# A gated mixture-of-experts block with per-position cross product: the program written out chunk by chunk, its opening rebuilt in two pairs of tiles, the low parts of t moved to GpSimd, and the end in two halves

## The chip, the cores and the metric

The kernel runs on one core of one Trainium2 chip. The metric is the time of the kernel on the device in microseconds (us); the median of three runs of the kernel before is 265.57 us (264.99 to 266.82). Engines go by the profile's names: PE is TensorE's matmul, PEld its weight load, DVE VectorE, ACT ScalarE, POOL GpSimd, SP SyncE.

## The reference, cut to what matters

The input x holds 32 sequences of 128 positions with 128 features. First each position's normalized vector is multiplied with one of 32 context matrices, chosen by position; then a second normalization goes into a router (15 experts, the best three kept with their softmax weights) and into 16 two-layer networks of width 128, the 16th being a shared one without a gate.

```python
x = x + tanh(g_xattn[0]) * einsum('bsd,sod->bso', layernorm(x), ctx_1024[itok])
xt = layernorm(x)
shared = relu(xt @ sW1 + sb1) @ sW2 + sb2
probs = softmax(xt @ router_W + router_b)          # 15 experts
cw = probs where among the top 3, else 0
h = relu(einsum('nd,edh->neh', xt, eW1) + eb1)
routed = einsum('ned,ne->nd', einsum('neh,ehd->ned', h, eW2) + eb2, cw)
x = x + tanh(g_ffn[0]) * (shared + routed)
```

## The kernel before

The 4096 tokens are cut in 8 chunks of 512 (16 positions of 32 sequences, four tiles of 128 tokens). In a chunk the 16 networks (u = 0 is the shared one) are gone through in 16 steps. Step u makes z(u), the first product, in three matmuls of 512 columns (high part by high part, low part of x by high part of w, and high by low: `product`, lines 441 to 443) into one of four PSUM banks. DVE's `scale` (lines 978, 989) turns z into t with the bias and the gate, ACT (line 755) copies the high part t_hi, and t_lo = t - t_hi is made on DVE for u = 1, 5, 9, 13 (line 998) and on POOL for the other twelve (line 426). `second`, three matmuls again, adds t(u) into `y_bank`; it runs LAG = 5 steps behind, so that step 4 of a chunk holds `second` of network 15 of the chunk before, then `finish_y` (line 574, the bias term of y), and `second` of network 0 of this chunk comes in step 5, once ACT has copied `y_bank` out into `y_sb` (`copy_y`, line 731). There is one `y_bank`.

Beside these steps the next chunks are prepared, by two tables that name the step in which each part is issued. Table A works for the chunk after next: `norm1`, `transpose1` (PE, line 453), `copy1` (ACT copies xnT out of `flip_bank`, line 700), `cross` (16 small products, line 470), `add` and `stats2` on DVE, `rsqrt2` on POOL (line 390, a power, with the sum var + eps on DVE, lines 853 and 1009), `shift2`, `norm2`. Table B works for the next chunk: `transpose2`, `hi`, `lo`, `router` (eight small products), `logits` (DVE), `exps` (ACT), `choose` (three DVE steps for the gates), `transpose3`, `copy3`. All engines go through their own instructions in order; where two parts are named for one step, B's come first, then A's, then y's.

```python
A_USUAL = dict(norm1=0, transpose1=3, copy1=3, cross=4, add=5, stats2=7, rsqrt2=9, shift2=10, norm2=10)
B_USUAL = dict(transpose2=0, hi=0, lo=1, router=3, logits=4, exps=4, choose=5, transpose3=9, copy3=8)
Y_COPY, Y_TRANSPOSE, Y_ADD = LAG - 1, 6, 7
```

SP issues the transfers: 16 context matrices for each chunk (`gather`, line 273), the gates to DRAM (line 281) and back, spread over all partitions, in four groups of 2, 4, 4 and 5 experts (line 302), and the stores (line 310). In the function `beside` the store of chunk c-1 stands ahead of the gates of chunk c+1. Chunks 1 to 4 are a loop of two rounds with two chunks in it; the others are written out.

The opening transposes the context matrices (line 591), makes chunk 0's cross product (line 483) in one piece of four tiles, adds it (line 876), normalizes, transposes (line 495), splits x into x_hi and x_lo, and then has the router, the gates and their transposes (line 525). Only then does z(0,0) start. The gates of the first six experts of chunk 0 are spread by PE (`spread_directly`, line 568) and copied by ACT (`copy_spread`, line 739), one after the other. The offsets (`offsets`, line 616: 16 products with one column) are made while that chain waits on other engines. The statistics of the first normalization of chunks 3 to 7 are all made in chunk 0.

Of the kernel before, what the change touches and what calls it, by code (L numbers as in the profile page):

```python
# [27 lines left out]
def held(eng, name, value):

    if isinstance(value, int):  # L30
        return value
    reg = eng.alloc_register(name)
    eng.reg_mov(reg, value)
    return reg


def before(chunk, n=1):
    return (chunk[0], chunk[1] - n)


def after(chunk):
    return (chunk[0], chunk[1] + 1)


def gated_moe_block(nc, x, itok, ctx_w, g_xattn, g_ffn, router_W, router_b, sW1, sb1, sW2, sb2,
                    eW1, eb1, eW2, eb2, out):

# [18 lines left out]
    NCHUNK = S // POS  # L66
    P = 128
    H = sW1.shape[1]
    assert D == P and H == P and NB == 32 and NCHUNK % 2 == 0
# [16 lines left out]
    A_FIRST = dict(norm1=2, transpose1=5, copy1=5, cross=6, add=7, stats2=8, rsqrt2=10, shift2=11, norm2=11)  # L86
    B_FIRST = dict(shift2=0, transpose2=2, hi=1, lo=2, router=4, logits=4, exps=4, choose=5, transpose3=9, copy3=8)

    Y_COPY, Y_TRANSPOSE, Y_ADD = LAG - 1, 6, 7

    def plan(c, left=NCHUNK):

        A, B = (A_FIRST, B_FIRST) if c[1] == 0 else (A_USUAL, B_USUAL)
        return [(after(c), B)] * (left > 1) + [(after(after(c)), A)] * (left > 2)

    CTX_LOADS = 4

# [13 lines left out]
    DIRECT_AT = [0, 0, 1, 2, 3, 4]  # L111
# [3 lines left out]
    DVE_LO = [1, 5, 9, 13]  # L115
    POOL_LO = [u for u in range(NE) if u not in DVE_LO]

    def lo_count(chunk, u, mine):

        return count(chunk, len(mine), len([v for v in mine if v <= u]))  # L120

    ctx = ExitStack()
    with ctx:
# [6 lines left out]
        def sem(name):  # L130
# [3 lines left out]

# [24 lines left out]
        bn1, mean_var1 = sb("bn1", [P, NTILE, 6]), sb("mean_var1", [P, NTILE, 2])  # L159
        var_eps1, rstd1, shift1 = sb("var_eps1", [P, NTILE]), sb("rstd1", [P, NTILE]), sb("shift1", [P, NTILE])  # L160
        bn2, mean_var2 = sb("bn2", [P, TILES, 6]), sb("mean_var2", [P, TILES, 2])
        var_eps2, rstd2, shift2 = sb("var_eps2", [P, TILES]), sb("rstd2", [P, TILES]), sb("shift2", [P, TILES])
        minus_half = sb("minus_half", [P, NTILE])
# [19 lines left out]

        early = gates_all[:, :, :].rearrange("p e c -> p (e c)")
        ctx_raw = early[:, 0:NMAT * P].rearrange("p (m d) -> p m d", m=NMAT)
# [4 lines left out]
        w1_raw = early[:, NMAT * P:NMAT * P + NE * H].rearrange("p (e h) -> p e h", e=NE)  # L190
# [6 lines left out]
        direct_bank = [y_bank, att_bank]  # L197


        idx_loaded, scales_loaded, biases_loaded, w1_loaded, w2_loaded, router_loaded, gates_written = (sem(n) for n in  # L200
            ("idx_loaded", "scales_loaded", "biases_loaded", "w1_loaded", "w2_loaded", "router_loaded",
             "gates_written"))
        ctx_loaded = [sem(f"ctx_loaded{n}") for n in range(CTX_LOADS)]
        x_loaded = [sem("x_first_loaded"), sem("x_second_loaded"), sem("x_rest_loaded")]
        ctx_gathered = [sem(f"ctx_gathered{p}") for p in range(2)]
# [964 lines left out]
```

## Time and profile before

| what | us |
|---|---|
| median of three runs (lowest, highest) | 265.57 (264.99, 266.82) |
| span of the profiled execution | 264.0 |
| median less that span | 1.6 |
| PE busy in the span | 237.7 |
| DVE, POOL, ACT busy | 198.2, 150.5, 135.6 |

The profile's span is the profiled execution's own time from its first instruction to its last; the measured time holds what lies around it too. All starts in the rows are counted from the beginning of the span. A busy PE is one that has a matmul in its pipeline: each matmul of 512 columns is shown as 0.39 us long, but the next one starts 0.23 us after it, so spacings are read from starts.

### The profile page before, as it was taken

Reading aid. Unit: us, or ns where it says so; the run is one execution under the profiler, and the core shown is the slowest. Engines: PE = TensorE matmul, PEld = TensorE weight load, DVE = VectorE, ACT = ScalarE, POOL = GpSimd, SP = SyncE. Lnnn points to the kernel's source line nnn. Section 1 sums busy time; section 2 is a strip of 40 time slices with the busy share of each in tenths; the row PEclk is TensorE's granted clock in tenths of the full one; section 3 lists DMA queues with packets and bytes.
Section 4 is the critical chain, followed back from the end, with each engine's and each line's share of the span. In section 5 each row is a group of like instructions: output and inputs, shape, how many; then the busy total and the mean of one; then the engine's idle time right before and its main releaser. Section 6 shows DMA issues by size and latency. Waiting matters only on the chain.

```text
span 264.0 us, 5117 instructions
## 1 busy us (share of the span) xinstructions
PE 237.7 (90%) x1297; PEld 191.5 (73%) x1297; DVE 198.2 (75%) x556; ACT 135.6 (51%) x259; POOL 150.5 (57%) x128
## 2 busy tenths in 40 slices
PE   0886559897999999999999999999999989999992
PEld 0786547665877888788878887888888868887881
DVE  4356885999996988698859976997698868766641
ACT  1454407834565377537752775277537544444430
POOL 5106332656765468546853685369547855675760
PEclk9998555997999999999999999999999999999999
DMA  6999923930993069706960696059406911770101
GB/s 169 240 273 227 212 81 95 322 108 13 344 312 94 12 188 351 258 12 192 363 235 9 175 369 245 8 171 367 176 15 206 357 66 44 260 338 2 41 1 40
DMA packets 32423, 46.14 MB, mean 175 GB/s; under 512 B 3833, under 2 KB 26394, under 8 KB 29458
## 3 DMA queue, kind: packets, MB, share of 16 engines
q1 hardware_dynamic: 32016, 45.77, 55.2%
q10 hardware_dynamic: 386, 0.13, 0.3%
q8 instruction: 8, 0.13, 0.2%
q14 instruction: 13, 0.11, 0.1%
HBM read 36.21 MB, written 2.34 MB: 146 GB/s over the span
## 4 chain that ended last, share of the span: by engine, by line
PE 59%; DVE 14%; POOL 7%; issue 7%; SPq 5%; ACT 4%; DMA 2%; ACTq 0%; DVEq 0%; POOLq 0%
PE y_bank L441 9%; PE z L441 9%; PE y_bank L442 9%; PE y_bank L443 8%; PE z L443 8%; PE z L442 8%; POOL t_lo L426 6%; DVE t_all L989 2%; PE att_bank L470 2%; ACT xn L686 2%; SPq L317 2%; DVE bn L842 2%; DMA x_sb<-in_x 2%; DVE shift L858 1%; PE flip_bank L495 1%
## 5 line engine op out<-in xcount | busy, mean ns | idle before, releaser
L426 POOL TENSOR_TENSOR t_lo<-t_all,t_hi 128x512 fp32r<-128x512 f32 x96 | 125.6, 1316 | 76.4 <-ACT t_hi L755 67.4
L755 ACT ACTIVATE t_hi<-t_all 128x512 fp32r<-128x512 f32 x128 | 79.4, 628 | 91.7 <-DVE t_all L989 81.9
L989 DVE SCALAR_TENSOR_TENSOR t_all<-z,neg_b1T,gates_all 128x512 f32<-128x512 f32 x120 | 87.6, 745 | 26.1 <-PE z L443 22.5
L441 PE MATMUL z<-x_hi,w_hi 128*128 128x512 f32 x128 | 54.9, 429 | 0.0
L441 PE MATMUL y_bank<-t_hi,w_hi 128*128 128x512 f32 x128 | 51.8, 404 | 1.3 <-ACT y_sb L731 1.3
L443 PE MATMUL z<-x_hi,w_lo 128*128 128x512 f32 x128 | 51.5, 402 | 0.0
L442 PE MATMUL y_bank<-t_lo,w_hi 128*128 128x512 f32 x128 | 51.1, 399 | 0.0
L442 PE MATMUL z<-x_lo,w_hi 128*128 128x512 f32 x128 | 51.0, 399 | 0.0
L443 PE MATMUL y_bank<-t_hi,w_lo 128*128 128x512 f32 x128 | 50.8, 397 | 0.0
L998 DVE TENSOR_TENSOR t_lo<-t_all,t_hi 128x512 fp32r<-128x512 f32 x32 | 25.7, 802 | 7.1 <-ACT t_hi L755 6.9
L390 POOL TENSOR_TENSOR rstd<-var_eps,minus_half 128x4 f32<-128x4 f32 x16 | 17.1, 1066 | 24.4 <-DVE var_eps L853 14.5
L441 PEld LDWEIGHTS y_bank<-t_hi,w_hi 128*128 128x128 f32 x128 | 24.1, 188 | 8.7 <-ACT y_sb L731 2.1
L686 ACT ACTIVATE xn<-x_sb,shift,rstd 128x128 f32<-128x128 f32 (+1 forms) x64 | 27.4, 483 | 4.7 <-DVE shift L858 4.7
L443 PEld LDWEIGHTS z<-x_hi,w_lo 128*128 128x128 f32 x128 | 24.6, 192 | 6.1
L441 PEld LDWEIGHTS z<-x_hi,w_hi 128*128 128x128 f32 x128 | 24.7, 193 | 5.6 <-issue 1.0
L443 PEld LDWEIGHTS y_bank<-t_hi,w_lo 128*128 128x128 f32 x128 | 24.3, 190 | 5.9
L442 PEld LDWEIGHTS y_bank<-t_lo,w_hi 128*128 128x128 f32 x128 | 24.4, 190 | 5.5
L442 PEld LDWEIGHTS z<-x_lo,w_hi 128*128 128x128 f32 x128 | 24.8, 194 | 4.2
L591 PE MATMUL z<-ident,gates_all 128*128 128x128 f32 x32 | 7.0, 398 | 7.7 <-DMA gates_all<-in_ctx 7.7
L591 PEld LDWEIGHTS z<-ident,gates_all 128*128 128x128 f32 x32 | 6.0, 212 | 8.3 <-issue 6.6
L961 DVE SCALAR_TENSOR_TENSOR out_sb<-small_bank,scales,x_sb 128x512 f32<-128x512 f32 x8 | 5.9, 741 | 5.1 <-PE small_bank L582 5.0
L511 PE MATMUL small_bank<-router_parts,x_hi 128*128 128x32 f32 x32 | 7.6, 263 | 2.3 <-ACT x_hi L708 1.5
(102 smaller groups left out, 243.1 us busy)
## 6 DMA issues: line engine op xcount, KB each, us to landing
gates_all<-gates_scratch SPq DMA_DIRECT2D x15, 1024.0 KB, 7.3
gates_all<-gates_scratch SPq DMA_DIRECT2D x8, 1280.0 KB, 7.4
ctx_of_pos<-ctxT SPq DMA_DIRECT2D x112, 64.0 KB, 4.9
gates_all<-gates_scratch SPq DMA_DIRECT2D x7, 512.0 KB, 4.3
gates_all<-in_ctx SPq DMA_DIRECT2D x4, 512.0 KB, 8.1
out_dram<-out_sb SPq DMA_DIRECT2D x32, 64.0 KB, 1.7
x_sb<-in_x SPq DMA_DIRECT2D x4, 384.0 KB, 9.2
gates_all<-in_L_ffn_eW SPq DMA_DIRECT2D x1, 960.0 KB, 6.4
```

The costliest lines, as they stand in the source:

```text
L390: pool.tensor_tensor(rstd, veps, minus_half[:, 0:veps.shape[-1]], ALU.pow).then_inc(rsd, 1)
L426: pool.tensor_tensor(t_lo[n][:, :], t[n], t_hi[n][:, :].bitcast(F32), ALU.subtract).then_inc(t_lo_made_pool, 1)
L441: nc.tensor.matmul(ps_out, wh, xh, start=start, stop=False)
L442: nc.tensor.matmul(ps_out, wh, xl, start=False, stop=False)
L443: return nc.tensor.matmul(ps_out, wl, xh, start=False, stop=stop)
L511: nc.tensor.matmul(small_bank[:, i * 2 * NE:(i + 1) * 2 * NE], x2_hi[p][:, sl], router_parts[:, :, :].rearrange("p h e -> p (h e)"), start ...
L591: mm = nc.tensor.transpose(z[m % Z_BANKS][:, i * P:(i + 1) * P], ctx_raw[:, m * TILES + i, :], ident[:, :])
L686: last = nc.scalar.activation(dst[:, i, :], x_sb[:, at, :].rearrange("p a d -> p (a d)"), ACT.Identity, bias=nmr[:, own], scale=rstd[:, own])
L755: nc.scalar.activation(t_hi[n][:, :], t[n], ACT.Copy).then_inc(t_hi_made, 1)
L961: nc.vector.scalar_tensor_tensor(out_sb[p][:, :, :].rearrange("p i d -> p (i d)"), small_bank[:, :], scales[:, 1:2], x_of(c), ALU.mult, AL ...
L989: nc.vector.scalar_tensor_tensor(t[n], z[u % Z_BANKS][:, :], neg_b1T[:, u:u + 1], gates_all[:, u - 1, :], ALU.max, ALU.mult).then_inc(t_re ...
L998: nc.vector.tensor_tensor(t_lo[n][:, :], t[n], t_hi[n][:, :].bitcast(F32), ALU.subtract).then_inc(t_lo_made_dve, 1)
```

## The change

All chunks are written out, and the loop and its registers are gone. Four things move.

1. The opening. The context loads take whole rows of 4 KB for a partition; x is loaded chunk by chunk, chunks 4 to 7 after the first gather of chunk 2 (16 DMAs in SP's queue). The norms of chunks 0 and 1 (first) and of chunk 0 (second) are done on DVE, and chunk 0's cross product, add, statistics, power, norm, transposes and x_hi, x_lo go in two halves of two tiles. PE issues z(0,0) around the router and z(0,1) to z(0,4) after it, then the offsets, and then the transposes of the gates. The low parts of the weights are split between POOL and DVE in small pieces.
2. All low parts of t are made on POOL, except networks 11, 13 and 15 of the last chunk (DVE). The sum var + eps goes from DVE to POOL too, ahead of each power.
3. The tables. The usual A table moves by one to three steps, and the transposes and the sum of y move from steps 6 and 7 to 10 and 11. The statistics of the first normalization are made two chunks ahead, step by step (LATE). In a product of `second` the low part of t comes last.
4. The end. `second` of network 15 comes after `finish_y`; y is copied, transposed, added and stored in two halves, the second one from ACT's queue.

ACT, chunks 3 to 5, steps 4 and 5. Before (x_hi is the next chunk's, xnT that of the chunk after next):

```order
L755 ACTIVATE t_hi<-t_all 128x512
L697 REGISTER_ALU
L700 ACTIVATE xnT<-flip_bank 128x512
L752 REGISTER_ALU
L755 ACTIVATE t_hi<-t_all 128x512
L712 ACTIVATE exps_sb<-logits 128x60
L728 REGISTER_ALU
L731 ACTIVATE y_sb<-y_bank 128x512
```

and in the changed kernel:

```order
L766 ACTIVATE t_hi<-t_all 128x512 x3
L725 ACTIVATE exps_sb<-logits 128x60
L708 ACTIVATE xnT<-flip_bank 128x512
L751 ACTIVATE y_sb<-y_bank 128x512
L766 ACTIVATE t_hi<-t_all 128x512 x4
```

The copy of xnT has moved from step 3 to step 4, between the exponentials and the copy of y.

PE in the same place, from the end of `second` of network 15. Before:

```order
L443 MATMUL y_bank<-t_hi,w_lo 128x512
L574 MATMUL y_bank<-gatesT_parts,off_rows 128x512
L458 REGISTER_ALU
L470 MATMUL att_bank<-ctx_of_pos,xnT 32x128 x16
L538 REGISTER_ALU
L441 MATMUL z<-x_hi,w_hi 128x512
L442 MATMUL z<-x_lo,w_hi 128x512
L443 MATMUL z<-x_hi,w_lo 128x512
L553 REGISTER_ALU
L441 MATMUL y_bank<-t_hi,w_hi 128x512
```

and in the changed kernel:

```order
L577 MATMUL y_bank<-gatesT_parts,off_rows 128x512
L432 MATMUL flip_bank<-ident,xn 128x128 x4
L533 MATMUL z<-x_hi,w_hi 128x512
L534 MATMUL z<-x_lo,w_hi 128x512
L535 MATMUL z<-x_hi,w_lo 128x512
L559 MATMUL y_bank<-t_hi,w_hi 128x512
```

Between `finish_y` and z(5) four transposes stand now, where the 16 products of `cross` stood.

PE in the opening of the changed kernel, from the last product of z(0,4) on:

```order
L535 MATMUL z<-x_hi,w_lo 128x512
L602 MATMUL small_bank<-biasT,w_raw 128x1 x16
L513 MATMUL flip_bank<-ident,gates_tok 112x128 x4
L559 MATMUL y_bank<-t_hi,w_hi 128x512
L560 MATMUL y_bank<-t_hi,w_lo 128x512
L561 MATMUL y_bank<-t_lo,w_hi 128x512
L571 MATMUL flip_bank<-gatesT_parts,selector 128x512
L460 MATMUL att_bank<-ctx_of_pos,xnT 32x128 x16
L571 MATMUL flip_bank<-gatesT_parts,selector 128x512 x5
L533 MATMUL z<-x_hi,w_hi 128x512
```

The 16 offset products (L602) stand ahead of the transposes of the gates, and z(0,5), the last row, stands behind all six spreads; before, the z products were dealt out between the spreads.

The diff, cut to its core:

```diff
-    A_USUAL = dict(norm1=0, transpose1=3, copy1=3, cross=4, add=5, stats2=7, rsqrt2=9, shift2=10, norm2=10)
+    A_USUAL = dict(shift1=0, norm1=0, transpose1=4, copy1=4, cross=6, add=8, stats2=9, rsqrt2=11, shift2=12, norm2=12)
     B_USUAL = dict(transpose2=0, hi=0, lo=1, router=3, logits=4, exps=4, choose=5, transpose3=9, copy3=8)
-    Y_COPY, Y_TRANSPOSE, Y_ADD = LAG - 1, 6, 7
+    Y_COPY, Y_TRANSPOSE, Y_ADD = LAG - 1, 10, 11
...
-    DVE_LO = [1, 5, 9, 13]
-    POOL_LO = [u for u in range(NE) if u not in DVE_LO]
+    def dve_lo(c):
+        return [11, 13, 15] if c == LAST else []
...
+            def rsqrt2(c):
+                pool.wait_ge(ln2_mean_var, c)
...
+                pool.tensor_scalar(var_eps2[:, :], mean_var2[:, :, 1], EPS, None, ALU.add).then_inc(ln2_var_eps, 1)
+                pool.wait_ge(ln2_var_eps, c)
+                pool.tensor_tensor(rstd2[:, :], var_eps2[:, :], minus_half[:, :], ALU.pow).then_inc(ln2_rstd, 1)
...
+            first_of_all()
+            for u in range(1, 5):
+                first(0, u)
+            offsets()
+            transpose_gates(0)
+            second(0, 0)
+            spread_directly(0)
+            cross(1)
+            spread_directly(1)
...
+            for c in range(NCHUNK):
+                if c + 3 < NCHUNK:
+                    gather(c + 3, range(0, POS // 2))
+                if c > 0:
+                    store(c - 1)
+                if c + 1 < NCHUNK:
+                    write_gates(c + 1)
+                    spread_gates(c + 1, range(0, len(GROUP) - 1))
...
+            for u in range(NE - LAG, NE - 1):
+                second(LAST, u)
+            finish_y(LAST)
+            second(LAST, NE - 1, last=True)
+            transpose_y_last(0)
+            transpose_y_last(1)
```

## Rows read from the trace of the kernel before

**Rows 1.** The page, part 1: busy us (share of the span) xinstructions of each engine.

```profile
PE 237.7 (90%) x1297; PEld 191.5 (73%) x1297; DVE 198.2 (75%) x556; ACT 135.6 (51%) x259; POOL 150.5 (57%) x128
```

**Rows 2.** Stages: from:to, us, busy of PE, PEld, DVE, ACT, POOL, PEclk, DMA share, GB/s.

```profile
24.81:39.59 14.78, 9.17 (x67) 7.97 (x66) 12.40 (x43) 4.04 (x8) 6.21 (x4) 0.50 0.68 155
...
49.58:71.60 22.02, 19.51 (x109) 14.97 (x108) 21.30 (x87) 10.16 (x21) 14.43 (x13) 0.92 0.51 161
71.60:98.94 27.34, 27.02 (x155) 21.34 (x153) 23.23 (x61) 15.67 (x31) 16.64 (x14) 1.00 0.51 160
98.94:125.43 26.49, 26.49 (x154) 21.36 (x153) 21.60 (x57) 15.57 (x32) 16.99 (x14) 1.00 0.62 204
...
204.88:230.79 25.91, 25.03 (x118) 20.21 (x117) 19.96 (x48) 12.92 (x23) 17.30 (x14) 1.00 0.51 178
```

**Rows 3.** Timeline of chunk 2 at step 4: start us, us, engine, line, tiles, count.

```profile
107.66 0.39 PE L574 MATMUL y_bank<-gatesT_parts,off_rows 80*128 80x512 f32 x1
...
107.98 1.08 PE L470 MATMUL att_bank<-ctx_of_pos,xnT 128*32 128x128 f32 x32
...
109.08 0.58 ACT L731 ACTIVATE y_sb<-y_bank 128x512 f32<-128x512 f32 x1
...
109.79 0.49 PE L441 MATMUL y_bank<-t_hi,w_hi 128*128 128x512 f32 x1
```

**Rows 4.** Timeline of chunk 6 at step 4, which has no cross product.

```profile
211.73 0.48 PE L441 MATMUL z<-x_hi,w_hi 128*128 128x512 f32 x1
...
213.43 0.40 PE L441 MATMUL z<-x_hi,w_hi 128*128 128x512 f32 x1
...
214.37 0.25 ACT L712 ACTIVATE exps_sb<-logits 128x60 f32<-128x60 f32 x1 [0.25 <-DVE logits L910]
214.53 0.58 ACT L731 ACTIVATE y_sb<-y_bank 128x512 f32<-128x512 f32 x1
...
215.16 0.50 PE L441 MATMUL y_bank<-t_hi,w_hi 128*128 128x512 f32 x1 [0.88 <-ACT y_sb L731]
```

**Rows 5.** Timeline of the SP queue in chunk 2.

```profile
117.42 1.92 SPq L310 DMA_DIRECT2D out_dram<-out_sb  x4
...
121.08 1.47 SPq L302 DMA_DIRECT2D gates_all<-gates_scratch  x3
```

**Rows 6.** Timeline of the opening.

```profile
16.38 3.83 PE L483 MATMUL att_bank<-ctxT,t_all 128*128 x32 [0.79 <-ACT t_all L800]
...
21.92 0.75 DVE L876 SCALAR_TENSOR_TENSOR x_sb<-att_bank,scales,x_sb 128x512 f32<-128x512 f32 x1
...
24.34 1.01 POOL L390 TENSOR_TENSOR rstd<-var_eps,minus_half 128x4 f32<-128x4 f32 x1 [2.59 <-DVE var_eps L1009]
...
24.77 3.37 PE L616 MATMUL z<-biasT,w_raw 128*128 128x1 f32 x16
...
25.39 2.30 DVE L858 SCALAR_TENSOR_TENSOR shift<-mean_var,rstd 128x4 f32<-128x4 f32 x1 [1.12 <-POOL rstd L390]
...
30.63 0.60 ACT L708 ACTIVATE x_hi<-flip_bank 128x512 fp32r<-128x512 f32 x1 [1.27 <-PE flip_bank L495]
...
38.84 1.10 PE L525 MATMUL flip_bank<-ident,gates_tok 128*112 128x128 f32 x4 [2.78 <-DVE gates_tok L951]
```

**Rows 7.** The chain that ended last: a z matmul at either clock.

```profile
40.37 0.43 PE z L442
...
86.32 0.24 PE z L442
```

**Rows 8.** The page, part 5: the low parts of t on GpSimd and on VectorE.

```profile
L426 POOL TENSOR_TENSOR t_lo<-t_all,t_hi 128x512 fp32r<-128x512 f32 x96 | 125.6, 1316 | 76.4 <-ACT t_hi L755 67.4
...
L998 DVE TENSOR_TENSOR t_lo<-t_all,t_hi 128x512 fp32r<-128x512 f32 x32 | 25.7, 802 | 7.1 <-ACT t_hi L755 6.9
```

**Rows 9.** Timeline of the opening: a GpSimd operation without a power.

```profile
1.54 0.21 POOL L374 TENSOR_TENSOR selector<-ident 80x16 fp32r<-80x16 f32 x1
```

**Rows 10.** Timeline of the end: the store.

```profile
260.48 1.72 SPq L310 DMA_DIRECT2D out_dram<-out_sb  x4
```

More of the change, by code:

```diff
@@ L429, in _ @@
-            experts((0, 0), plan((0, 0)))
-            with pool.Fori(0, LOOPS) as k:
-                for r in (1, 2):
-                    experts((k, r), plan((k, r)))
-            for n, c in enumerate(TAIL):
-                experts(c, plan(c, len(TAIL) - n))
+            rsqrt_first(0)
+            rsqrt_first(1)
+            lo_w1(0)
+            lo_w1(1)
+            for n in range(len(W2_LO_POOL)):
+                lo_w2(n)
+            low(0, 0)
+            for n in range(2, len(W1_LO_POOL)):
+                lo_w1(n)
@@ L437, in _ @@
+            for c in range(NCHUNK):
+                for u in range(NE):
+                    for f, at_step in plan(c):
+                        if at_step.get("rsqrt1") == u:
+                            rsqrt1(f)
+                        if at_step.get("rsqrt2") == u:
+                            rsqrt2(f)
+                    if not on_dve(c, u) and (c > 0 or u > 0):
+                        low(c, u)
         @block.tensor
         def _(pe):
-            def product(ps_out, wh, wl, xh, xl, start, stop):
-                nc.tensor.matmul(ps_out, wh, xh, start=start, stop=False)
-                nc.tensor.matmul(ps_out, wh, xl, start=False, stop=False)
-                return nc.tensor.matmul(ps_out, wl, xh, start=False, stop=stop)
@@ L658, in experts @@
-                    if u == Y_TRANSPOSE and c[1] > 0:
-                        transpose_y(before(c), after(c) if left > 1 else c)
-            experts((0, 0), plan((0, 0)))
-            with pe.Fori(0, LOOPS) as k:
-                for r in (1, 2):
-                    experts((k, r), plan((k, r)))
-            for n, c in enumerate(TAIL):
-                experts(c, plan(c, len(TAIL) - n), len(TAIL) - n)
-            for u in range(NE - LAG, NE):
-                second(c, u)
-            finish_y(c)
@@ new lines, in _ @@
+            act.wait_ge(scales_loaded, 32)
+            nc.scalar.activation(scales[:, :], scales_in[:, :], ACT.Tanh).then_inc(scales_ready, 1)
+            copy_ctx(0)
+            copy_ctx(2)
+            act.wait_ge(xn_transposed, 1)
+            act.wait_ge(zeros_set, 1)
+            for q in range(Q):
+                own = slice(32 * q, 32 * q + 32)
+                src = flip_bank[:, :].rearrange("p (i t) -> p i t", i=TILES)[:, :, own]
+                last = nc.scalar.activation(xnT_first[:, :, q, own], src, ACT.Copy)
@@ L828, in _ @@
-            with act.Fori(0, LOOPS) as k:
-                for r in (1, 2):
-                    experts((k, r), plan((k, r)))
-            for n, c in enumerate(TAIL):
-                experts(c, plan(c, len(TAIL) - n))
-            copy_y(c)
+                    if u == Y_COPY and c > 0:
+                        copy_y(c - 1)
+            act.wait_ge(y_done, LAST + 1)
+            act.wait_ge(y_transposed, LAST)
+            for half in range(2):
+                own = slice(half * HALF, half * HALF + HALF)
+                nc.scalar.activation(y_sb[:, own], y_bank[:, own], ACT.Copy).then_inc(y_copied, 1)
```

1240 lines of the change are left out of this document (643 added, 597 removed).

## The prediction

> **What bounds the kernel now.** I read the page's busy row first: PE has work in its pipeline for 237.7 of 264 us, the others far less [rows 1]. Then the table by stage. From the first z matmul of chunk 2 on, PE is busy without a break, 26.49 us for a chunk; chunk 1 takes 27.34, and chunk 6, which has no cross product, 25.91 of which PE is busy 25.03 [rows 2]. So from 71.60 us on every microsecond that PE waits more is paid in full, and every relief of DVE or POOL there is worth nothing. Before 71.60 PE is not full: it is busy 9.17 of 14.78 us ahead of the first z, at a granted clock of 0.50, which is its lower level of 1.2 GHz, and 19.51 of 22.02 us in the latter part of chunk 0 [rows 2]. A gain can come from there, from PE's few waits and from the end. Then I read one step of the timeline, step 4, where y leaves its only bank.
>
> **Step 4: the copy of y (my main term).** In chunk 2 `finish_y` starts at 107.66; the cross product follows at 107.98 and keeps PE for about 1 us; meanwhile ACT starts the copy of y at 109.08, takes 0.58, and the first `second` of the chunk starts at 109.79 [rows 3]. The copy is just in time, because the cross product lies over it. Chunk 6 shows the same step without a cross product: z(4) starts at 211.73, z(5) 1.70 us later, the exponentials 2.64 and the copy of y 2.80 us after z(4); `second` starts 3.43 us after z(4), and PE has stood idle for 0.88 us with ACT as its releaser [rows 4]. The changed tables move the cross product to step 6, put PE's transposes of xn in its place, and put ACT's copy of xnT between exponentials and copy of y. Worked on chunk 6's row: the copy of y starts at 2.80 + 0.58 (the xnT copy has the shape of the y copy) = 3.38 after z(4), ends at 3.96, `second` can start at about 4.0. PE is ready at 1.70 + 0.5 (four transposes; the gates' four took 1.10 at half clock [rows 6]) + three matmuls of 0.24 [rows 7] = 2.9. Stall 1.1 us. It falls in chunks 2 to 5, which follow the usual A table (in chunk 2 the router's products stand there too, but they also delay the exponentials, and the difference stays): 4 x 1.1 = **+4.4 us**. Chunks 6 and 7 have no A part and keep the stall they have: 0. Bounds: 0 if ACT gets through earlier, 2 us a chunk if the logits, on which the exponentials wait, come later. Chunk 1 has the split of x_hi in the place of the xnT copy, the same price, with less after it: 0.7.
>
> **Gates come later.** SP goes through its queue in order, and the store of chunk c-1 stands ahead of the gates of c+1. The store starts at 117.42, 18.5 us into the chunk, and the spreads at 121.08 [rows 5]. The sum for the store moves from step 7 to step 11, about 4.5 us of chunk later, so the first spread starts some 26.5 us into the chunk instead of 22.1. A chunk will last 27.6, and network 1, the first that needs a gate, comes 2.8 us after that, at 30.4: the spread has 3.9 us to land, near the edge. I take nothing for chunks 2 to 5, up to 1 us each as the upper bound, and 0.5 in chunk 1, whose gates stand behind 16 DMAs of x as well. With the 0.7 above chunk 1 pays **+1.2 us**.
>
> **POOL and DVE.** Sixteen low parts of 1.32 [rows 8] are 21.1 us a chunk. Two powers of 1.01 [rows 6] come on top, and two sums whose price on POOL the trace doesn't show: at least 0.21, a small operation without a power [rows 9], at most 1.01, the power; I take 0.21, since four elements a lane are to be added. So 23.5 us, at most 25.2, against a chunk of 26.5: POOL follows, and since `second` runs five steps behind z, delays of 1 to 2 us are absorbed. DVE is rid of four subtractions a chunk and gets statistics spread over all chunks in return; it isn't on the path after 71.6. Both: 0. In the opening a shift of four elements a lane took DVE 2.30 us, because POOL was subtracting weights [rows 6]; where POOL is almost always subtracting, such a wait can meet each small DVE operation between SBUF tiles. By the Trainium skill, SBUF (State Buffer), Who interferes with whom, VectorE and GpSimd hold their common port for whole instructions, and a VectorE operation with two SBUF inputs waits while GpSimd reads; that rule speaks against this change, and the 2.30 agrees with it.
>
> **The opening.** Before, the cross product of chunk 0 starts at 16.38 and takes 3.83, its sum starts at 21.92, x_hi at 30.63 [rows 6]. Its start stays near 16.5, since the same eight groups of transposes stand ahead of it. With halves the first sum needs only 1.9 of it, but stands behind chunk 1's norm on DVE, which waits for a power: about 19.9. Then half a sum (0.4), half the statistics, a power (1.01 and its sum), a norm; the second half's statistics follow, its own power, norm, transposes and copy, together some 6.5 us: x_hi complete near 26.4 instead of 31.2. Now PE: five z of three matmuls and the router (1.7) at 0.43 a matmul [rows 7] would be 8.2 us; with the clock back at full for about the last third, near 6.9: 33.3. Now the offsets, which lay in PE's idle time, stand on its path: 16 pieces took 3.37, 32 are there, at least 3.9 at full clock: 37.2, and with the transposes of the gates 38.2. That row ended at 39.94 before [rows 6]. So nearly five microseconds of the shorter chain shrink to 1.7. From there z(0,5) waits for the ladder of spreads and copies, one PE matmul and one ACT copy for each of six experts: it took from 39.94 to 49.58 before, and the ladder, with a copy of weights and a cross product inside, takes about 10.1 now: 48.3. The z products that were issued ahead save nothing there, as PE waited on the ladder anyway; with them gone PE idles, and the clock is likely to be low when z(0,5) starts. The rest of chunk 0: 11 steps of six matmuls at 0.235 = 15.5, router, cross product and three sets of transposes 3.5, about 2.3 for the low clock, about 1.0 for norms that come late: 22.3, against 22.02. z(1,0) at 70.6 instead of 71.6: **-1.0 us**. Bounds: the clock stays full and the ladder is short: 62.5 (-9); offsets and the start of z(0,5) at half clock throughout: 74.5 (+3).
>
> **The end.** The last sum ends at 260.45 and the store takes 1.72 to issue [rows 10]. Halves let the first half's store go out earlier and the second from another queue: **-0.4**, between 0 and -1.
>
> **Sum.** -1.0 + 1.2 + 4.4 - 0.4 = +4.2 us, a span of 268.2. The median of the runs lies 1.6 above the span of the profiled execution; the shift is carried over: 265.6 + 4.2 = **269.8 us**, 1.6% slower.
>
> **Rivals.**
> *The opening wins (the other side).* One mechanism: PE's clock is at full through z(0,0) to z(0,4), and the ladder starts by 35. Price: z(1,0) at 62.5, so -9.1 + 1.2 + 4.4 - 0.4 = -3.9: 261.7. It decides (faster by 1%) once z(1,0) starts before 63.7. For it: five z really are out of the way, and chunk 0's DVE is relieved of statistics (21.30 busy of 22.02 [rows 2]). Against: the clock was at 0.50 in just this stretch while PE was busy for 62% of it [rows 2], and there PE has no more work at first than before.
> *The copy of y is hidden.* DVE without subtractions delivers logits earlier, ACT follows, no stall: -1.0 + 0.5 - 0.4 = -0.9: 264.7, no change that can be told. Against: in chunk 6 `scale` already follows z(4) at once, and the stall is there.
> *The gates come late.* The spread gates miss network 1 or 3 by a microsecond in each chunk, the logits slip too: +1 x 5: 274.8.
> *DVE blocked by POOL.* Six small operations a chunk, each waiting up to 1.3 us: DVE 21.60 [rows 2] less four subtractions of 0.80 [rows 8], with about 1.1 of statistics and 7.8 of waits: 27.3 us for a chunk, over PE's 26.5; six chunks, +0.8 each: 274.6. This is the Trainium skill's rule on the common port carried to its end. For it, the 2.30; against it, most of DVE's work reads PSUM, and scale lies on it undisturbed.
>
> **Chances.** The forecast 0.42 (its own range 266.5 to 272.5), the opening wins 0.17, the copy hidden 0.20, gates late 0.14, DVE blocked 0.07. The other cases lie at 261.7 to 274.8; the range takes their centres in and leaves out their outer halves, about 2 in 10: 261.5 to 275.0. About 1% either way can't be told from no change. Faster: the second case and a little, 0.18. Within 1% (262.9 to 268.2): the hidden copy and the low end of the forecast, 0.27. Slower: 0.55.
>
> **What would show it.** Right: a PE wait on ACT's y_sb of about 1.1 us in each of chunks 2 to 5 and chunks of 27.6 us; offsets between z(0,4) and the transposes of the gates; z(1,0) near 70.6; POOL busy 23 to 24 us a chunk. Wrong: chunks of 26.5 or less; z(1,0) before 65; DVE operations of over 1 us in number, with PE waiting for t.

## The result and the profile after

The changed kernel takes 280.49 us (median of 4, 279.79 to 282.3) against 266.07 us of the kernel before in the same session: a ratio of 1.054, 95% interval 1.048 to 1.059. It is slower, as forecast, but by 14.4 us and not by 4.2, and outside the range. The profiled execution has a span of 280.3 us against 264.0; it is the longest of the four, whose spans go down to 277.8. The page's busy row of the changed kernel, the answer to [rows 1]:

```profile
PE 241.8 (86%) x1297; PEld 191.2 (68%) x1297; DVE 185.2 (66%) x526; ACT 132.2 (47%) x250; POOL 190.2 (68%) x183
```

PE runs the same 1297 matmuls, but its share has fallen from 90% to 86%: it is busy for 4.1 us more and idle for 12.2 us more, so most of the loss is waiting. VectorE gave away 13 us and GpSimd took 40. The stages of the changed kernel answer to [rows 2] (from:to, us, busy of PE, PEld, DVE, ACT, POOL, PEclk, DMA share, GB/s). The first four lines run from the first z to z(0,5), the next to z(1,0), the last three from one chunk's first `second` product to the next one's, for chunks 1, 2 and 3:

```profile
26.72:33.60 6.88, 6.88 (x20) 5.74 (x21) 5.34 (x27) 2.71 (x4) 4.43 (x6) 0.51 0.33 92
33.60:34.40 0.80, 0.80 (x6) 0.63 (x5) 0.77 (x2) 0.00 (x0) 0.80 (x2) 1.00 0.53 144
34.40:38.70 4.30, 4.30 (x34) 4.30 (x33) 1.67 (x3) 0.00 (x0) 1.63 (x3) 0.79 0.09 27
38.70:50.12 11.42, 7.80 (x47) 4.53 (x46) 6.21 (x20) 7.15 (x12) 2.44 (x3) 0.65 0.64 209
50.12:73.00 22.88, 20.32 (x117) 15.69 (x116) 16.65 (x52) 12.30 (x24) 16.17 (x15) 0.92 0.43 118
...
83.33:115.73 32.40, 28.36 (x165) 22.49 (x165) 24.93 (x70) 17.92 (x37) 24.78 (x22) 1.00 0.57 183
115.73:145.78 30.05, 28.31 (x154) 22.31 (x154) 21.48 (x61) 15.54 (x31) 22.85 (x20) 0.95 0.52 168
145.78:174.44 28.66, 26.93 (x154) 21.25 (x154) 21.41 (x61) 15.46 (x31) 22.86 (x20) 1.00 0.61 199
```

Two things are to be seen. The first `second` product of chunk 1 starts at 83.33 here and at 83.29 before, so the opening won nothing, though its z started at 26.72 instead of 39.59. And a steady chunk lasts 28.66 us in which PE is busy for 26.93: the loss lies behind 83 us. From there on the distances from chunk to chunk were 26.5, 26.6, 26.5, 26.5, 25.8 and 24.1 us, and are 32.4, 30.1, 28.7, 28.7, 27.3 and 25.3, a sum of 16.4 us more. (Chunk 2's line has the granted clock at 0.95: PE ran at the lower level from 115.4 to 118.8, around the wait of this chunk's step 4. It was busy for 28.31 us there and for 26.93 in chunk 3, so the clock costs 1.4 us in this execution.)

What PE waited for, in order of size, from the table of waits after 40 us (engine, line, releaser: us in total, times, longest):

```profile
PE y_bank L559 <- ACT y_sb L751: 9.6, 7, 1.5
...
PE flip_bank L571 <- ACT gates_all L758: 3.5, 4, 1.5
...
PE flip_bank L432 <- ACT xn L687: 3.1, 2, 1.7
...
PE flip_bank L480 <- ACT xn L699: 1.7, 2, 1.1
```

The copy of y is first, in all seven chunks. By the single waits in the trace it is 1.03 us ahead of chunk 1's first `second` product (none before), 1.47 to 1.49 ahead of those of chunks 2 to 5 (none before), 1.10 in chunk 6 (0.88 before) and 1.55 in chunk 7 (0.38 before): 8.3 us more. Step 4 of chunk 3 in the timeline answers to [rows 3] and [rows 4]:

```profile
141.29 0.48 PE L533 MATMUL z<-x_hi,w_hi 128*128 128x512 f32 x1
...
142.76 0.40 PE L577 MATMUL y_bank<-gatesT_parts,off_rows 80*128 80x512 f32 x1
...
143.00 0.60 PE L432 MATMUL flip_bank<-ident,xn 128*128 128x128 f32 x4
...
143.44 0.22 DVE L966 TENSOR_REDUCE logit_max<-logits 128x4 f32<-128x60 f32 x1
...
143.69 0.78 DVE L968 TENSOR_TENSOR logits<-logits,logit_max 128x60 f32<-128x60 f32 x1
...
144.50 0.25 ACT L725 ACTIVATE exps_sb<-logits 128x60 f32<-128x60 f32 x1 [0.81 <-DVE logits L968]
144.66 0.58 ACT L708 ACTIVATE xnT<-flip_bank 128x512 f32<-128x512 f32 x1
145.14 0.59 ACT L751 ACTIVATE y_sb<-y_bank 128x512 f32<-128x512 f32 x1
...
145.78 0.50 PE L559 MATMUL y_bank<-t_hi,w_hi 128*128 128x512 f32 x1 [1.49 <-ACT y_sb L751]
```

y was complete at about 143.0. ACT could have copied it from 143.7 on, when it had made t_hi; in its order of issue two pieces stand ahead, and the first of them waits for VectorE. The subtraction on 60 elements a lane took 0.78 us, where the maximum just ahead of it, over as many, took 0.22, and so did this subtraction before. GpSimd was making a low part of t when it came, and the subtraction is the one of the four logits operations with two inputs in SBUF. So the exponentials start 3.21 us after z(4) and not 2.64.

The shifts, small operations of VectorE that follow a power on GpSimd, show the same, in part 5 of the page:

```profile
L864 DVE SCALAR_TENSOR_TENSOR shift<-mean_var,rstd 128x4 f32<-128x4 f32 x6 | 7.5, 1256 | 6.8 <-POOL rstd L347 6.8
L940 DVE SCALAR_TENSOR_TENSOR shift<-mean_var,rstd 128x4 f32<-128x4 f32 x7 | 8.2, 1167 | 5.5 <-POOL rstd L364 5.5
```

Four elements a lane take 1.2 us on average, and before them VectorE stands idle for the power, which queues behind low parts on GpSimd. In the kernel before, the shifts and the subtraction take (duration in ns, shortest/median/longest):

```profile
L858 DVE SCALAR_TENSOR_TENSOR shift<-mean_var,rstd x16: 143/157/2300, 9.2 to 201.2; 128x4 f32<-128x4 f32 x16
L910 DVE TENSOR_TENSOR logits<-logits,logit_max x8: 220/221/269, 35.3 to 214.1; 128x60 f32<-128x60 f32 x8
```

The timeline shows how a shift gets so long. GpSimd goes on to its next low part as soon as the power is made, and the shift lasts until that low part of about 1.28 us is done:

```profile
136.72 1.04 POOL L347 TENSOR_TENSOR rstd<-var_eps,minus_half 128x4 f32<-128x4 f32 x1
137.73 2.56 POOL L383 TENSOR_TENSOR t_lo<-t_all,t_hi 128x512 fp32r<-128x512 f32 x2
137.79 1.25 DVE L864 SCALAR_TENSOR_TENSOR shift<-mean_var,rstd 128x4 f32<-128x4 f32 x1 [1.81 <-POOL rstd L347]
```

Chunk 7 has neither exponentials nor a copy of xn in step 4, and yet PE waits there for the copy of y. VectorE waits for the gates that SP spreads, so t, its high part and the copy of y behind it come late on ACT:

```profile
250.61 1.41 DVE L1038 SCALAR_TENSOR_TENSOR t_all<-z,neg_b1T,gates_all 128x512 f32<-128x512 f32 x2 [2.90 <-DMA gates_all<-gates_scratch]
...
255.04 0.58 ACT L751 ACTIVATE y_sb<-y_bank 128x512 f32<-128x512 f32 x1
```

Last, the opening, in the timeline:

```profile
26.72 0.80 PE L541 MATMUL z<-x_hi,w_hi 128*128 128x512 f32 x1 [0.47 <-ACT x_hi L714]
...
34.33 4.45 PE L602 MATMUL small_bank<-biasT,w_raw 128*128 128x1 f32 x32
...
35.42 0.69 DVE L1007 TENSOR_TENSOR gates_tok<-gates_tok 128x60 fp32r<-128x60 f32 x1
...
38.65 1.08 PE L513 MATMUL flip_bank<-ident,gates_tok 128*112 128x128 f32 x4
...
41.11 0.77 PE L571 MATMUL flip_bank<-gatesT_parts,selector 80*128 80x512 f32 x1
```

The order of events is the forecast's, each later than it said: x_hi complete at 26.7 (26.4), the five z done near 34.3 (33.3), 4.45 us of offsets (3.9) ahead of gates that were ready at 36.1, their transposes done at 39.7 (38.2), which is only 0.2 us ahead of the 39.94 of before.

### The profile page after: what moved, and what is told of

Its sections match the earlier page's. It is cut to its first block, busy times and chain, and to the rows that moved or that the text cites. A ratio compares the mean times of both kernels' runs of the same rounds, so it can differ in the third digit from the quotient of the medians.

```text
span 280.3 us, 4658 instructions
## 1 busy us (share of the span) xinstructions
PE 241.8 (86%) x1297; PEld 191.2 (68%) x1297; DVE 185.2 (66%) x526; ACT 132.2 (47%) x250; POOL 190.2 (68%) x183
## 4 chain that ended last, share of the span: by engine, by line
PE 63%; POOL 10%; issue 8%; DVE 7%; DMA 5%; ACT 3%; SPq 1%; DVEq 0%; POOLq 0%; ACTq 0%
PE y_bank L559 9%; PE z L533 9%; PE y_bank L560 8%; PE y_bank L561 8%; PE z L535 8%; PE z L534 8%; POOL t_lo L383 7%; PE att_bank L460 2%; DMA gates_all<-gates_scratch 2%; PE z L416 2%; DMA gates_all<-in_ctx 2%; PE small_bank L602 2%; ACT y_sb L751 1%; DVE logits L968 1%; PE small_bank L499 1%
## 5 line engine op out<-in xcount | busy, mean ns | idle before, releaser
L383 POOL TENSOR_TENSOR t_lo<-t_all,t_hi 128x512 fp32r<-128x512 f32 x125 | 159.7, 1292 | 60.8 <-ACT t_hi L766 58.9
L1038 DVE SCALAR_TENSOR_TENSOR t_all<-z,neg_b1T,gates_all 128x512 f32<-128x512 f32 x120 | 88.6, 744 | 54.1 <-PE z L535 33.7
L559 PE MATMUL y_bank<-t_hi,w_hi 128*128 128x512 f32 x128 | 52.5, 410 | 9.6 <-ACT y_sb L751 9.6
L560 PE MATMUL y_bank<-t_hi,w_lo 128*128 128x512 f32 x128 | 51.4, 401 | 0.0
L535 PEld LDWEIGHTS z<-x_hi,w_lo 128*128 128x128 f32 x127 | 24.7, 194 | 6.1
L699 ACT ACTIVATE xn<-x_sb,shift,rstd 128x128 f32<-128x128 f32 x28 | 12.2, 484 | 9.2 <-DVE shift L940 9.2
L687 ACT ACTIVATE xn<-x_sb,shift,rstd 128x128 f32<-128x128 f32 x24 | 10.5, 483 | 9.3 <-DVE shift L864 9.3
L416 PE MATMUL z<-ident,gates_all 128*128 128x128 f32 x32 | 6.3, 365 | 7.9 <-DMA gates_all<-in_ctx 7.9
L864 DVE SCALAR_TENSOR_TENSOR shift<-mean_var,rstd 128x4 f32<-128x4 f32 x6 | 7.5, 1256 | 6.8 <-POOL rstd L347 6.8
L940 DVE SCALAR_TENSOR_TENSOR shift<-mean_var,rstd 128x4 f32<-128x4 f32 x7 | 8.2, 1167 | 5.5 <-POOL rstd L364 5.5
L416 PEld LDWEIGHTS z<-ident,gates_all 128*128 128x128 f32 x32 | 5.3, 194 | 8.4 <-issue 7.8
L345 POOL TENSOR_SCALAR var_eps<-mean_var 128x4 f32<-128x4 f32 x8 | 1.8, 230 | 11.3 <-DVE mean_var L859 11.3
```

The source lines that it names most:

```text
L383: pool.tensor_tensor(t_lo[n][:, :], t[n], t_hi[n][:, :].bitcast(F32), ALU.subtract).then_inc(t_lo_made_pool, 1)
L416: mm = nc.tensor.transpose(z[m % Z_BANKS][:, i * P:(i + 1) * P], ctx_raw[:, n, j + i, :], ident[:, :])
L535: nc.tensor.matmul(zu, w1_lo[:, u, :], x2_hi[p][:, :], start=False, stop=True).then_inc(z_done, 1)
L559: nc.tensor.matmul(y_bank[:, :], w2_hi[:, u, :], t_hi[n][:, :], start=u == 0, stop=False)
L560: nc.tensor.matmul(y_bank[:, :], w2_lo[:, u, :], t_hi[n][:, :], start=False, stop=False)
L687: last = nc.scalar.activation(xn[:, i, :], x_sb[:, c * TILES + i, :], ACT.Identity, bias=shift1[:, i:i + 1], scale=rstd1[:, i:i + 1])
```

## The experiments

Each kernel is compared with the kernel before; the profiled span stands in brackets. "Distances" are those from a chunk's first `second` product to the next one's.

**e1: the copy of y ahead of everything else in step 4 of the changed kernel.**

```diff
                         hi_t(c, u)
+                    if u == Y_COPY and c > 0:
+                        copy_y(c - 1)
                     for f, at in plan(c):
...
-                    if u == Y_COPY and c > 0:
-                        copy_y(c - 1)
```

> The changed kernel with one edit: ACT copies y as the first part of step 4, ahead of the exponentials and of the copy of xnT. Theory 1 (the order on ACT at step 4 makes PE wait for y_sb): the seven waits of up to 1.9 us, 9.6 us by the profile, shrink to under 0.3 us each, and the time falls by 7 to 10 us, to about 272. Rival (PE was late anyway, because t and the norms come late behind GpSimd): the waits turn up at the next step instead, and the time falls by under 3 us.

Measured: 271.70 us, ratio 1.019 (1.013 to 1.025) [269.3]. One moved instruction takes back 8.8 of the 14.4 us. Its waits:

```profile
PE flip_bank L571 <- ACT gates_all L758: 3.5, 4, 1.4
...
PE y_bank L559 <- ACT y_sb L751: 1.3, 3, 0.5
```

The wait for y falls from 9.6 to 1.3 us, and the distances to 30.0, 27.0, 27.1, 27.1, 26.6 and 24.1. What is left against before sits in chunk 1 (3.5 us) and in about 0.6 us for each steady chunk. Chunk 7 gains 1.2 us of its wait too, though the edit leaves its order as it was: VectorE waited 1.52 us for the spread gates there instead of 2.90. So about 1.2 us of the 8.8 come in this roundabout way.

**e13: the copy of y between the two pieces**, behind the exponentials and ahead of the copy of xn.

```diff
+                        if u == Y_COPY and c > 0 and f == c + 1:
+                            copy_y(c - 1)
-                    if u == Y_COPY and c > 0:
+                    if u == Y_COPY and c == LAST:
                         copy_y(c - 1)
```

> The changed kernel with the copy of y in step 4 behind the exponentials and ahead of the copy of xn. It splits the wait of 1.65 us a chunk. Theory (each piece ahead of the copy of y costs its own length: the copy of xn 0.6 us, and the exponentials, which wait for logits that a low part on GpSimd holds up, the other 1.0 us): the wait falls to about 1.0 us a chunk and the time to about 276 us, midway between 280.5 (both ahead) and 271.7 (neither). Rival (the copy of xn is the piece that costs, since it waits for transposes that TensorE starts only after the step's y product): 272 to 273 us.

Measured: 278.81 us, ratio 1.050 (1.043 to 1.056) [276.2]. Step 4 of chunk 3 in its timeline:

```profile
142.64 0.25 ACT L725 ACTIVATE exps_sb<-logits 128x60 f32<-128x60 f32 x1 [0.81 <-DVE logits L970]
142.80 0.58 ACT L751 ACTIVATE y_sb<-y_bank 128x512 f32<-128x512 f32 x1
143.28 0.59 ACT L708 ACTIVATE xnT<-flip_bank 128x512 f32<-128x512 f32 x1
...
143.43 0.50 PE L559 MATMUL y_bank<-t_hi,w_hi 128*128 128x512 f32 x1 [0.98 <-ACT y_sb L751]
```

The wait is 0.98 instead of 1.49 us, so the copy of xn costs about its length and the exponentials the larger rest, which is the theory's split; the distances of chunks 3 and 4 fall by 0.5. The time fell by less than the 4.5 expected, 1.7 us by medians (4.1 by the spans, of which 1.4 are the clock of chunk 2); the seven waits sum to 6.8 instead of 9.6 us. The rival's 272 to 273 us is out.

**e3: the table alone.** The kernel before with the changed kernel's steps for table A.

```diff
-    A_USUAL = dict(norm1=0, transpose1=3, copy1=3, cross=4, add=5, stats2=7, rsqrt2=9, shift2=10, norm2=10)
+    A_USUAL = dict(norm1=0, transpose1=4, copy1=4, cross=6, add=8, stats2=9, rsqrt2=11, shift2=12, norm2=12)
```

> The kernel before with one edit: the usual A table of the changed kernel (transpose and copy of xn in step 4 instead of 3, cross product in 6 instead of 4, its sum, statistics, power and norm two to three steps later). Theory 1 (the order at step 4): a wait of 1.1 us for y_sb in each of the chunks 1 to 5 that use the table, 270 to 271 in all. Rival (the waits need the loaded GpSimd): under 0.3 us a chunk, no change that can be told.

Measured: 276.29 us, ratio 1.034 (1.028 to 1.039) [274.9]: one line of numbers makes seven tenths of the loss. Step 4 of chunk 2:

```profile
112.75 0.25 ACT L712 ACTIVATE exps_sb<-logits 128x60 f32<-128x60 f32 x1 [0.25 <-DVE logits L910]
112.91 0.58 ACT L700 ACTIVATE xnT<-flip_bank 128x512 f32<-128x512 f32 x1
113.39 0.59 ACT L731 ACTIVATE y_sb<-y_bank 128x512 f32<-128x512 f32 x1
...
114.11 0.50 PE L441 MATMUL y_bank<-t_hi,w_hi 128*128 128x512 f32 x1 [1.09 <-ACT y_sb L731]
```

Here the subtraction takes 0.22 us and the wait is 1.09 us, the forecast's 1.1. The 0.4 us on top in the changed kernel belong to the slower logits. The time is over 5 us above the 270 to 271 expected: the distances of chunks 2 to 5 grow by 1.5 to 1.8 us and not by 1.1, for which the next run has the reason, and chunk 1's by 3.3, with PE at its lower clock from 84.2 to 87.6. In step 4 of chunk 1 the wait was 1.96 us, as the subtraction took 1.02 us there, with as many low parts on GpSimd as before.

**e14: the same table with the copy of y first**, in the kernel before (the edits of e3 and e1 together).

> The kernel before with the changed kernel's table for the steady chunks, and the copy of y first in step 4. Theory (what the table costs, 9.7 us when it was changed alone, is the copy of y behind two pieces, and only 1 to 2 us is anything else): 266 to 268 us. Rival (the table itself, with its later cross matmul, addition and statistics, makes the loss by what is late behind it): 272 us or more.

Measured: 269.35 us, ratio 1.011 (1.006 to 1.015) [268.3], between theory and rival. Of the 10.2 us (276.29 less 266.07) some 7 are the order in step 4, and about 3 come from the table itself. Its table of waits says how:

```profile
PE att_bank L525 <- DVE x_sb L876: 3.1, 5, 1.7
```

With `cross` at 6 and the sum at 8, the transposes of the gates at 9, which use the same bank, wait for the sum. The 1.7 us are in chunk 0, where the kernel before waits too; in four later chunks the step is 0.5 us longer each.

**e2: all low parts on GpSimd, alone**, in the kernel before.

```diff
-    DVE_LO = [1, 5, 9, 13]
+    DVE_LO = []
```

> The kernel before with one edit: all low parts of t on GpSimd, none on VectorE. Theory 1: GpSimd has 21 us of work in chunks of 26.5, so the time stays within 1 us of before. Theory 2 (GpSimd's subtractions hold up VectorE's small operations between SBUF tiles, as the logits' subtraction that took 0.78 instead of 0.22 us in the changed kernel, and the shifts that took 1.25 instead of 0.16): the copy of y, which is just in time in the kernel before, comes 0.5 us late in each chunk, and norms too: 3 to 6 us more, about 270.

Measured: 264.20 us, ratio 0.991 (0.988 to 0.994) [262.4]. It is a gain, of the size of 1%, more than theory 1 allowed, and theory 2 is out. Most of it lies ahead of chunk 1: chunk 0's first `second` product comes 0.8 us earlier (but not in e8, which has the same opening), and from it to chunk 1's takes 32.5 instead of 32.9 us. The steady chunks stay at 26.4 to 26.5:

```profile
108.55:134.94 26.39, 26.39 (x155) 21.28 (x154) 18.86 (x53) 15.67 (x30) 20.98 (x18) 1.00 0.63 208
```

GpSimd makes sixteen low parts a chunk here, as in the changed kernel, and is busy for 20.98 of 26.39 us. And the two small operations are as short as before:

```profile
L858 DVE SCALAR_TENSOR_TENSOR shift<-mean_var,rstd x16: 143/152/2301, 9.2 to 198.4; 128x4 f32<-128x4 f32 x16
L910 DVE TENSOR_TENSOR logits<-logits,logit_max x8: 220/222/306, 35.1 to 212.6; 128x60 f32<-128x60 f32 x8
```

So it isn't GpSimd's load that makes them long, but what GpSimd is doing at the moment at which they come. With the tables of before, a steady chunk's shift falls into a gap between two of GpSimd's operations (in chunk 2 the power is done at 119.14, the shift takes from 119.28 to 119.42, and the next low part starts at 119.44); in the changed kernel it comes directly behind the power, and so directly behind the start of the next low part.

**e4: the low parts back on VectorE in the changed kernel** (networks 1, 5, 9 and 13 of every chunk but the last).

> The changed kernel with the low parts 1, 5, 9 and 13 of each chunk back on VectorE (the last chunk keeps its own three). Theory 2 (GpSimd's load delays VectorE and its own powers): chunks get 0.5 to 1 us shorter, the time falls by 3 to 6 us, to about 276. Theory 1 alone (order at step 4 only): the time stays within 1.5 us of 280.5.

Measured: 282.59 us, ratio 1.058 (1.052 to 1.063) [281.6]. The steady chunks gain 0.75 us (27.9), chunks 0 and 1 lose 3.3 together; of chunk 1's share of 1.7, 1.5 is PE busy for longer, with its clock at the lower level from 85.2 to 88.6. The total is above what either theory allowed. The subtraction of the logits takes 0.53 us in the steady chunks and not 0.22, though GpSimd is busy there for 17.72 us of a chunk, much as before. So the move to GpSimd isn't the culprit by itself.

**e7: e1 and e4 together.**

> The kernel with the copy of y first in step 4, and the four low parts of a chunk back on VectorE. Theory (shift's wait in step 0): it goes with the queue on GpSimd shorter by four low parts only if the power is then earlier; chunks 3 to 5 between 26.5 and 26.9 us, chunk 0 longer by 1.5 us as in the run with the low parts back alone, time 270 to 272 us. Rival (GpSimd's load costs nothing): chunks stay at 27.1 us and the time rises to 273 or more by the longer chunk 0.

Measured: 273.38 us, ratio 1.030 (1.023 to 1.036) [270.8]. The steady chunks take 26.5 to 27.0 us, as the theory had it, but the time is the rival's: chunk 1 is 2.0 us longer than in e1 and chunk 0 ends 0.8 later. Fewer low parts on GpSimd free the powers in the steady state. That they load VectorE where it is short, in chunks 0 and 1, isn't shown by this run alone: 1.6 of chunk 1's 2.0 us is PE busy for longer (29.75 against 28.18 us), at the lower clock from 83.9 to 87.3.

**e6: e1 with the statistics two steps earlier**, so that the power is done before the step in which VectorE needs it.

```diff
-    LATE = dict(stats1=13, means1=14, rsqrt1=15)
+    LATE = dict(stats1=11, means1=12, rsqrt1=13)
```

> The kernel with the copy of y first in step 4, and the statistics of chunk c+3 taken two steps earlier (11, 12, 13 instead of 13, 14, 15), so that the power on GpSimd is done before step 0 of the next chunk, where VectorE's shift waits for it 1.8 us ahead of the low part of x that the router needs. Theory (that wait is what keeps chunks 3 to 5 at 27.11 us instead of 26.5): 26.6 us a chunk, time about 269 us. Rival (the 16 low parts on GpSimd keep them there): 27.1 us a chunk, time 271.7 us.

Measured: 269.03 us, ratio 1.013 (1.006 to 1.019) [267.1]. Theory borne out, by the steady chunks and by the time (2.7 us under e1 by the medians of two sessions, 1.7 by the two ratios). Its windows of chunks 2 and 3:

```profile
111.72:138.42 26.70, 26.59 (x154) 21.26 (x153) 21.30 (x62) 15.49 (x30) 23.47 (x22) 1.00 0.60 199
138.42:165.09 26.67, 26.67 (x154) 21.26 (x153) 20.66 (x61) 15.59 (x30) 22.60 (x20) 1.00 0.59 194
```

PE is full again, with GpSimd as loaded as in the changed kernel. The second cost was the shift of the first normalization (`shift1=0`): it waits for a power and holds up the low part of x, and with it the router; PE's three waits ahead of the router's products, 0.7 us in all in e1, are gone. What is left against before is chunk 1, 28.8 us: it has the router and the transposes of two chunks in it (8 router pairs instead of 4), which the short chunk 0 left behind.

**e5: table A back in the changed kernel**, the copy of y untouched.

> The changed kernel with the earlier table of norm1, transposes and the cross matmuls for the steady chunks (copy of xn at step 3 instead of 4); everything else as changed. Theory (the copy of xn ahead of the copy of y in step 4 is the main cost): only the exponentials stay ahead of the copy of y, so the distance from one chunk's first y product to the next falls from 28.65 to about 27.5 us in chunks 3 to 5, and the time to about 273.5 us (between 271.7, which is what moving the copy of y ahead of both gave, and 275). Rival (the low parts on GpSimd or the waits in the opening make the loss, and the order on ScalarE adds little): 278 to 281 us.

Measured: 288.08 us (the median of three; a fourth took 293.62), ratio 1.084 (1.076 to 1.092) [286.2]. Theory and rival both missed. The cross product of chunk 3's step 4:

```profile
142.03 0.39 PE L577 MATMUL y_bank<-gatesT_parts,off_rows 80*128 80x512 f32 x1
144.94 0.32 PE L460 MATMUL att_bank<-ctx_of_pos,xnT 128*32 128x128 f32 x4 [2.52 <-issue]
```

The wait has no releaser in the view, and ACT's copy of xn had ended at 142.4. What the cross product also needs are the 16 context matrices, and the changed SP order puts the second half of them behind three spreads of gates and takes 5.3 us from issue to landing; the last of the eight landed at 144.85 here, 0.09 us ahead of the product. The next two chunks show the same 0.09: landed at 175.37 and 206.18, products started at 175.46 and 206.27. So PE waits for this transfer; that the SP order makes it late is read off the queue, and no run moved it alone. By this reading the changed SP order needs the later `cross` of the changed table: the parts of the change can't be undone one at a time.

**e9: e6 with the offsets dealt out** four by four behind the spreads of chunk 0's gates.

```diff
-            offsets()
             transpose_gates(0)
...
                         spread_directly(u + 1)
+                        offsets(u - 1)
```

> The kernel with the copy of y first and the statistics early (269.0 us), and in the opening the 16 offsets' matmuls dealt out four by four behind the spreads of the gates in steps 1 to 4, instead of 4.45 us in a row ahead of the transposes of chunk 0's gates. Theory (the offsets in front of gates that VectorE has ready 2.5 us earlier are what the new opening gives back first, and the 1.5 us gaps between the spreads hold four of them each): the transposes of the gates start at about 36.2 instead of 38.6, z of unit 5 at 47.5 instead of 49.7, the first y product of chunk 1 at 80.5 instead of 82.9, time 266.6 us. Rival (chunk 0's end is set by the gates of chunk 1, which are due at step 13 and wait for VectorE, not by its start): chunk 1 starts at 82 to 83 as before, time 269 us.

Measured: 268.91 us (the median of eight; two others took 272.10 and 274.08), ratio 1.008 (1.005 to 1.011) [268.1], no gain over e6 that can be told. The gates' transposes did come earlier, at 36.4 instead of 38.7. But PE had waited 1.4 us for the gates, and soon after fell to its lower clock:

```profile
40.98 0.79 PE L571 MATMUL flip_bank<-gatesT_parts,selector 80*128 80x512 f32 x1 [0.69 <-ACT gates_all L760]
41.58 1.70 PE L603 MATMUL small_bank<-biasT,w_raw 128*128 128x1 f32 x8
43.14 0.77 PE L571 MATMUL flip_bank<-gatesT_parts,selector 80*128 80x512 f32 x1
...
49.54 0.77 PE L533 MATMUL z<-x_hi,w_hi 128*128 128x512 f32 x1
```

Four offsets take 1.70 us at this level, where all 16 had taken 4.45 in a row, the first 2.6 us of them at the full clock. A step is now 2.13 us of work instead of 1.48 of mostly waiting, and z(0,5) starts at 49.5 instead of 50.3. Of that, 0.6 us reach chunk 1; the rest of the kernel took more in this execution (chunk 1 29.7 instead of 28.8 us, chunks 3 and 4 27.0 and 27.1 instead of 26.7 and 26.6), which stays unexplained.

**e8 and e12: a kernel better than both.** e8 is e2 with the copy of y first in step 4; e12 adds the end in two halves.

> The kernel before with all low parts on GpSimd and the copy of y ahead of the exponentials in step 4. Theory: chunks 6 and 7 lose the waits of 0.9 and 0.5 us for the copy of y, nothing else moves; 264.2 us of the run with the low parts alone becomes 262.8 us, 1.4% under before. Rival (the exponentials, now behind the copy, make the gates late): 264.5 us or more.

Measured: 263.97 us, ratio 0.991 (0.987 to 0.994) [262.2]: the waits in chunks 6 and 7 are 0.5 us shorter in the one and unchanged in the other, and nothing is lost in the steady chunks; it is between the 262.8 of the theory and the rival's 264.5, and against e2's 264.20 no difference can be told.

> The kernel before with all low parts on GpSimd, the copy of y first in step 4, and the end in two halves (copy, transposes, sum and store of the last chunk). Theory: the stretch from the last chunk's first y product to the end is shorter by 0.1 to 0.4 us, as the changed kernel's was by 0.1, time 263.7 us. Rival (the second copy and the second store of the end cost more than the overlap gives): 264.0 to 264.5 us.

Measured over five rounds: 263.54 us, ratio 0.989 (0.985 to 0.992) [261.5]. From the last chunk's first `second` product to the end it takes 24.4 us, e8 24.7. This is the lowest median of all: the kernel before with two pieces of the change, the low parts and the end, and with the copy of y first, 3 us under it. Its interval overlaps with those of e8 and e2, and most of this gain is there in e2 already.

## Why the prediction was wrong

**The main term had the mechanism, and missed in size.** The step says "Stall 1.1 us. It falls in chunks 2 to 5", with 0.7 in chunk 1 and nothing in 6 and 7: 5.1 us. The waits for the copy of y grew by 8.3 us, and e1 takes back 8.8. Three things are in the difference. First, 1.5 us: chunks 2 to 5 wait 1.48 and not 1.1. The row it was worked on [rows 4] had logits that took 0.22 us apiece; where a low part on GpSimd is under way, the subtraction takes 0.57 to 0.80 in chunks 2 to 5, while e3 waits 1.09 without that. The forecast had this effect two paragraphs later and costed it at nothing, because VectorE "isn't on the path after 71.6". It is on the path at one place, between router and exponentials, because ACT's queue ties the copy of y to them; the forecast's own bound, 2 us a chunk "if the logits, on which the exponentials wait, come later", allowed for it. Second, 0.6 us in chunks 1 and 6 together. Third, 1.2 us in chunk 7: from `finish_y` to the first product of `second` it takes 2.63 us instead of 1.45. By the timeline that isn't the order on ACT, which is the same in e1, but the late gates. A steady chunk as a whole, chunk 3, is 2.2 us longer than before: 1.55 of it go with e1 and 0.4 more with e6.

**POOL and DVE: "Both: 0" failed.** GpSimd's load was sized well (22.8 us a chunk, forecast 23.5), and it does keep up. What was missed is the shift of the first normalization, new in each chunk at step 0, ahead of x_lo in VectorE's queue: e6 gives it 1.7 to 2.7 us, besides what the slow logits put on the main term. By the Trainium skill, SBUF (State Buffer), Who interferes with whom, a VectorE operation with two SBUF inputs contends with a GpSimd operation that reads SBUF. The 1256 and 1167 ns of the shifts and the 0.78 of the logits agree with it. Carried to its end (the rival "DVE blocked", 27.3 us of VectorE a chunk) it is too strong: VectorE was busy 21.4 us of 28.7, and e2, with as many low parts on GpSimd, has shifts of 152 ns. What counts is which operations meet. A rule on an engine's waits has to be put to the few instructions that another engine's queue waits for, not to the engine's sum.

**Gates come later: nothing in chunks 2 to 5, right; nothing in chunk 7, wrong.** VectorE waited for spread gates five times, 9.6 us in all (never before): once in chunk 1, twice each at the start of chunks 6 and 7. In chunk 7 it reaches PE through the copy of y, 1.2 us, as said. The steady chunks of e6 are at PE's full pace with the same SP order, so there it costs next to nothing.

**Chunk 1: +1.2 forecast, +5.9 measured** (32.4 against 26.5 us). 2.4 of it are the copy of y's order, 1.2 the statistics (from e1 and e6), and of the last 2.3, 1.6 are work (PE is busy for 28.07 us of e6's chunk 1 and was for 26.50 before), a router and transposes that belonged to chunk 0 before, and 0.7 are a wait for a norm. The forecast counted z products that were moved ahead and not what was left behind.

**The opening: -1.0 forecast, +1.4 measured at z(1,0)** (73.0 against 71.6), and 0 at the first `second` product of chunk 1. Against the 70.6 that the forecast gave z(1,0), 2.4 us are missing: 1.0 in the z products, 0.5 in the offsets (4.45 for 3.9), 0.3 in the ladder (10.4 us from the transposes' end to z(0,5), for 10.1) and 0.6 in the rest of chunk 0 ("22.3, against 22.02"; it took 22.9). So the step that failed lies ahead of the ladder: the z products and offsets took back 1.5 of the 1.7 us that the shorter chain was to keep. The ladder was sized well, with 3.5 us of waits and a mean granted clock of 0.65 in it. e9 brings the transposes 2.4 us forward and z(0,5) by 0.7, so taking the offsets out of the way isn't enough.

**The end: -0.4 forecast**, 0.1 in the changed kernel (24.63 against 24.76) and 0.3 in e12.

## What to carry to other kernels

An engine's queue is a chain of promises: a cheap copy that frees the only bank of an accumulator must not stand behind something that waits for a third engine, and one line of issue order was worth 3% here. Judge an offload to GpSimd by the small VectorE operations that another engine waits for, and by what GpSimd starts just ahead of them: the same sixteen low parts cost nothing under one table and made the shifts eight times as long under another. And don't expect a matched set of parts to come apart: the table that lost 10 us by itself seems, by e5, to have covered for the transfer order beside it.

## What was unexpected in the hardware

A VectorE subtraction on 60 elements a lane took 0.22 us in the steady chunks before and up to 0.80 in those of the changed kernel, and one on four elements took 1.2 us on average where it met low parts on GpSimd, while `scale`, which reads PSUM, stayed at 0.74. A power on GpSimd, 1.01 us long on four elements a lane, didn't do this: in the kernel before, the subtraction at 51.79 took 0.22 us inside the power from 51.20 to 52.21. And moving all low parts to GpSimd in the kernel before made it 0.9% faster.

16 offsets of one column each, 32 matmuls, take 4.45 us in a row and 6.8 (four times 1.70) when dealt out into a stretch at the lower clock. In the changed kernel PE had work in its pipeline without a gap from 26.7, and its granted clock fell at 36.9, 2.6 us into these 32 matmuls. In e9 they filled PE's gaps, so that it showed as busy throughout, and the clock stayed at 0.50 from 41.0 to 54.7: filling the gaps with this work didn't bring it back.
